# Embedding gathers released by other steps of the matrix engine, in a pairwise-interaction kernel

**Profile.** One profiled execution on the slowest core, in us unless ns is written; L12 is line 12 of the kernel. 1 busy time (PEld: TensorE's weight loads), 2 busy tenths in 40 slices (PEclk: granted clock), 3 DMA queues, 4 the chain that ended last, 5 costly groups with the idle time before them and its releaser, 6 DMA issues.

```text
span 416.3 us, 13815 instructions
## 1 busy us (share of the span) xinstructions
PE 373.6 (90%) x4656; PEld 282.4 (68%) x4656; DVE 350.1 (84%) x447; ACT 320.7 (77%) x2951; POOL 241.8 (58%) x260
## 2 busy tenths in 40 slices
PE   0284789999899998999899998999899998999987
PEld 0163467687687777677687776777677876768766
DVE  0158898999889997999979997999979998999962
ACT  1127887779967997779967997779976997779982
POOL 5767777776656774666746774667646775620000
PEclk9999999999999999999999999999999999999999
DMA  3576671111101110111101111111111111100000
GB/s 85 176 225 194 215 215 32 27 28 23 28 18 24 28 28 18 26 26 27 25 18 25 26 28 20 26 23 28 24 22 21 29 24 24 23 16 2 2 2 0
DMA packets 14565, 19.28 MB, mean 46 GB/s; under 512 B 7192, under 2 KB 7840, under 8 KB 14496
## 3 DMA queue, kind: packets, MB, share of 16 engines
q0 software_dynamic: 8192, 8.40, 10.1%
q1 hardware_dynamic: 6304, 10.00, 7.7%
HBM read 18.39 MB, written 0.00 MB: 44 GB/s over the span
## 4 chain that ended last, share of the span: by engine, by line
PE 41%; ACT 36%; DVE 12%; issue 5%; POOL 3%; DMA 2%; DVEq 0%
ACT prod_s L350 33%; PE side_ps L556 11%; PE u_ps L541 10%; PE u_ps L534 9%; DVE prod_s L450 6%; DVE prod_t L429 4%; POOL emb L307 3%; PE side_ps L590 3%; PE u_ps L524 3%; PE u_ps L507 2%; ACT h_t L364 2%; DVE h L460 1%; DMA emb<-tbl,ids_sb 1%; PE u_ps L617 1%; ACT h_t L370 1%
## 5 line engine op out<-in xcount | busy, mean ns | idle before, releaser
L350 ACT ACTIVATE prod_s<-prod_s 128x64 f32<-128x64 f32 x1440 | 301.2, 426 | 87.1 <-DVE prod_s L450 87.1
L307 POOL DMA_INDIRECT emb<-tbl,ids_sb x256 | 241.6, 944 | 127.2 <-PE u_ps L541 57.7
L350 ACT ACTIVATION_READ_ACCUMULATOR prod_s<-prod_s 128x1 f32 x1440 | 288.8, 340 | 0.0
L429 DVE TENSOR_TENSOR prod_t<-u_ps,emb_t 128x1024 f32<-128x1024 f32 x128 | 155.6, 1215 | 3.9 <-PE u_ps L534 3.9
L450 DVE TENSOR_TENSOR prod_s<-u_ps,emb 128x1024 f32<-128x1024 f32 (+3 forms) x160 | 137.1, 898 | 24.7 <-PE u_ps L541 24.0
L534 PEld LDWEIGHTS u_ps<-emb_t,k_sb 64*128 64x128 f32 x2048 | 128.7, 192 | 29.3 <-issue 16.0
L534 PE MATMUL u_ps<-emb_t,k_sb 64*128 64x128 f32 x2048 | 133.8, 279 | 3.9 <-DVE prod_t L429 2.1
L541 PE MATMUL u_ps<-k_sb,emb_t 64*128 64x512 f32 (+3 forms) x640 | 117.3, 485 | 7.2 <-DVE emb_t L416 6.9
L541 PEld LDWEIGHTS u_ps<-k_sb,emb_t 64*128 64x128 f32 x640 | 51.3, 188 | 33.2 <-issue 24.3
L556 PE MATMUL side_ps<-prod_t,pick_sb 128*32 128x256 f32 x1024 | 63.3, 382 | 8.6 <-ACT y_row L378 8.5
L556 PEld LDWEIGHTS side_ps<-prod_t,pick_sb 128*32 128x32 f32 x1024 | 32.0, 109 | 27.9 <-ACT y_row L378 9.8
(11 more groups left out here) (26 smaller groups left out, 56.9 us busy)
## 6 DMA issues: line engine op xcount, KB each, us to landing
k_sb<-k_pairs SPq DMA_DIRECT2D x15, 512.0 KB, 4.4
emb<-tbl,ids_sb POOLq DMA_INDIRECT x256, 2.6
w_sb<-w SPq DMA_DIRECT2D x1, 1024.0 KB
w_sb<-w SPq DMA_DIRECT2D x1, 512.0 KB
k_sb<-k_pairs SPq DMA_DIRECT2D x1, 256.0 KB
h<-dense SPq DMA_DIRECT2D x8, 8.0 KB
out<-y_row SPq DMA_DIRECT2D x8, 0.5 KB
ids_sb<-ids SPq DMA_DIRECT2D x1, 112.0 KB, 2.5
```

The costliest lines, as they stand in the source:

```text
L307: nc.gpsimd.indirect_dma_start(emb[t % EMBS][:, f * EMBED:(f + 1) * EMBED], None, tables[f], bass.IndirectOffsetOnAxis(ap=ids_sb[:, t, f:f ...
L350: done = nc.scalar.activation(slot, slot, ACT.Copy, accum_out=acc_ps[:, t % 2, column:column + 1])
L429: done = nc.vector.tensor_tensor(prod_t[at % TRING][:].rearrange("p (h x) -> p h x", h=HALVES), u, low.unsqueeze(1).to_broadcast([P, HALVE ...
```

**Starting point.**

| | before |
|---|---|
| median of 3 runs | 419.63 us |
| the profiled execution: its own time, its span | 418.12 us, 416.3 us |
| PE busy | 373.6 us (90%) |
| DVE busy | 350.1 us (84%) |
| ACT busy | 320.7 us (77%) |
| POOL busy, of which the 256 gathers (944 ns each) | 241.8 us (58%), 241.6 us |
| granted clock of PE, mean | 0.996 |
| share of the chain that ended last: PE, ACT, DVE | 41%, 36%, 12% |

**Computes.**

```python
e = jnp.stack([tbl_0[ids[:, 0]], ..., tbl_31[ids[:, 31]]], axis=1)     # 1024 x 32 x 64
p = e[:, ROW_IDX]; q = e[:, COL_IDX]                                   # the 496 pairs i < j
z = jnp.einsum('bne,hne,bnh->bn', p, kernel, q)                        # kernel 64 x 496 x 64
h = jnp.concatenate([z, dense_ctx], axis=1)
h = jnp.maximum(h @ W_top1 + b_top1, 0.0)                              # 512 -> 512
h = jnp.maximum(h @ W_top2 + b_top2, 0.0)                              # 512 -> 256
return h @ W_top3                                                      # 256 -> 1
```

**Change tried.** Every gather from the second tile on is tied to another step of PE. The early ones of a tile start with block 11 of the tile before instead of block 6, and the last one waits for block 10 instead of block 6. The steps are no longer one block each: some are a single pick (`("pick", n)` is the n-th turned block's) or a quarter of the MLP's first two layers (`("mlp", n)`, with a semaphore `mlp_step` of its own), and some blocks have no gather. In the first tile the gathers 24 to 31 wait for one slot each, the last for block 13 instead of 7. The early turn moves from after block 26 to after block 28.

```diff
-GATHER_AT = list(range(6, NB))
-OWN_GATHER_AT = list(range(FIELDS - len(GATHER_AT)))
-FIRST_GATHERS = {16: ("turn", 0, 1), 18: ("u", 0, 2), 20: ("turn", 0, 2), 23: ("u", 0, 4), 24: ("u", 0, 5),
-                 27: ("u", 0, 6), 29: ("turn", 0, 3), 31: ("u", 0, 7)}
+GATHER_AT = [
+    ("u", 11), ("u", 13), ("mlp", 2), ("u", 14), ("u", 15), ("u", 17), ("u", 18), ("mlp", 3), ("u", 19), ("u", 20),
+    ("u", 22), ("u", 23), ("pick", 1), ("u", 24), ("u", 25), ("pick", 4), ("pick", 7), ("u", 27), ("u", 29),
+    ("u", 30), ("pick", 10)]
+OWN_GATHER_AT = [
+    ("u", 0), ("u", 2), ("u", 3), ("u", 4), ("pick", 12), ("pick", 15), ("u", 6), ("u", 7), ("u", 9), ("mlp", 0),
+    ("u", 10)]
+FIRST_GATHERS = {16: ("turn", 0, 1), 18: ("u", 0, 2), 20: ("turn", 0, 2), 23: ("u", 0, 4), 24: ("u", 0, 6),
+                 25: ("u", 0, 7), 26: ("u", 0, 8), 27: ("u", 0, 9), 28: ("u", 0, 10), 29: ("u", 0, 11),
+                 30: ("u", 0, 12), 31: ("u", 0, 13)}
...
+def gather_step(t, f):
+
+    early = f < len(GATHER_AT)
+    tile, step = (t - 1, GATHER_AT[f]) if early else (t, OWN_GATHER_AT[f - len(GATHER_AT)])
+    if tile == 0 and step[0] == "mlp":
+
+        step = ("u", MLP_STEPS_AT[step[1]])
+    return tile, step
+
+
 def gather_at(t, f):
 
-    early = f < len(GATHER_AT)
-    return (t - 1) * NB + GATHER_AT[f] if early else t * NB + OWN_GATHER_AT[f - len(GATHER_AT)]
+    tile, (kind, at) = gather_step(t, f)
+    if kind == "pick":
+        at = PICKS_AT[at // PORTION]
+    if kind == "mlp":
+        at = MLP_STEPS_AT[at]
+    return tile * NB + at
...
-EARLY_TURN_AT = 26
+EARLY_TURN_AT = 28
...
+PICKS_AT = [SUMS_AT, LATE_SUMS_AT, SPREAD_AT, LATE_SPREAD_AT]
+MLP_STEPS_AT = [HIDDEN1_AT, HIDDEN1_AT, LATE_HIDDEN1_AT, HIDDEN2_AT]
...
                     if t > 0:
-                        pool.wait_ge(slot_filled, used(*divmod(gather_at(t, f), NB)))
+                        tile, (kind, at) = gather_step(t, f)
+                        if kind == "u":
+                            pool.wait_ge(slot_filled, used(tile, at))
+                        elif kind == "pick":
+                            of = tile - 1 if at >= 3 * PORTION else tile
+                            pool.wait_ge(picked, of * NT + at + 1)
+                        else:
+                            pool.wait_ge(mlp_step, (tile - 1) * len(MLP_STEPS_AT) + at + 1)
...
-                if portion == 1:
-                    done.then_inc(mlp_mm, 1)
+                    if m == 3:
+                        done.then_inc(mlp_mm, 1)
+                    else:
+                        done.then_inc(mlp_step, 1)
...
-                done.then_inc(mlp_mm, 1)
+                    if m == 1:
+                        done.then_inc(mlp_mm, 1)
+                    else:
+                        done.then_inc(mlp_step, 1)
```

More of the change, by code:

```diff
@@ L268, in build @@
         mlp_mm = sem("mlp_mm")
+        mlp_step = sem("mlp_step")
         logit_mm = sem("logit_mm")
```

**After the run.** Change in run time: +0.4%.

The change made the kernel slower by 0.4%: 420.79 us (median of 17 runs, 419.38 to 421.97) against 419.36 us for the kernel before in the same comparison (17 runs, 417.61 to 419.94), a ratio of 1.004 with a 95% interval of 1.0026 to 1.0053. The profiled execution of the kernel after took 420.11 us, with a span of 418.3 us.

A forecast was written before the change was run, and what follows sets the result against it. Each tile of 47.4 us was taken as bound by PE, then ACT's row sums, and the first tile by DVE and the turns' round trips. Savings under 0.7 us over seven tiles summed to about 0: 419.5 us, range 417.8 to 421.5.

The forecast's parts named there:

- The early turn moves and PE's sum stays, so the move costs nothing: From the second tile on: the 0.64 us turn moves behind blocks 27 and 28; PE's sum stays, DVE returns in time.
- Neither stage waits for a gather, so there is little to gain from spacing them: From the second tile on: neither PE's nor ACT's stage waits for landings; 0 to 0.1 us saved a tile.
- The landings become tight, with 0.3 us left: Before the early turn: last gather landed at 116.5, turn starting at 116.82; about 0.7 us left at block 5's turn.
- The first tile loses nothing: First tile: chain is DVE and the turns' round trips; the last eight gathers still land before their turns.
- the likeliest case: Whole kernel: no change, 419.5 us, chance 0.48.
- the slower outcome: Whole kernel: landing margin missed by 0.3 us a tile and 1 us in the first, about 422 us; slower, chance 0.27.

**Why the prediction of no change was wrong.**

**Main cause.** The change moves the early turn (the transposes for the next tile, 0.5 to 0.64 us of PE) from ahead of block 27 to behind block 28. PE's blocks and turns share three PSUM slots in a fixed order, so this move changes whose slot block 30 inherits: no longer block 27's but block 28's, the diagonal one. DVE needs 1.23 us for that product, no more than for its others, but PE now has only a turn and one block to do between filling block 28 and wanting its slot back, where before it had two blocks (1.73 and 0.92 us) between filling block 27 and wanting that slot. PE waits 0.24 us in each tile that has an early turn, seven of them, in the part of the tile where PE is on the critical chain, and 7 x 0.24 gives 1.7 us of the 1.8 us that the seven tiles lost. With the turn's move alone in the kernel before, the time was 420.81 us against 419.52 (ratio 1.0037), within noise the measured loss of 0.4%. With DVE's product of block 28 cut to half and everything else as in the kernel after, the time was 418.75 us against 419.37 for the kernel before, and PE's blocks 29 and 30 took 1.84 us again instead of 2.08.

**The early turn moves and PE's sum stays, so the move costs nothing: this step failed.** The prediction summed PE's durations, which do stay (0.14 us less on the turn, 0.15 us more on block 27), and looked at DVE only for whether it would be back in time for the next tile. That part held: DVE still idled 0.24 us before block 0. It did not follow the slots one by one through the new order, where the move costs 0.24 us a tile. The numbers for it were in the trace: the diagonal block's product takes 1.2 us on DVE after PE has filled it, plus about 0.1 us on either side for the signals (0.05 until DVE starts, 0.11 until PE's weight load), 1.39 us in all, from 117.49 to 118.88 us in the tile looked at. PE has a turn of 0.50 us and a block of about 0.9 us to do in that time, and would have loaded block 30's weights at about 118.66 us, before the last of these matmuls are through; they came 0.22 us later. The two figures are so near each other that only a count to the tenth shows the wait.

**Neither stage waits for a gather, so there is little to gain from spacing them: right.** PE's wait until gathers are issued went from 11.0 us (26 times) to 10.1 us (21 times), and no tile got shorter by it. With the early turn after block 28, six tiles of seven took 47.62 or 47.63 us with the old gathers and 47.64 or 47.65 us with the new ones, and the whole 420.81 and 420.79 us. Forecast was a gain of 0 to 0.1 us a tile.

**The landings become tight, with 0.3 us left: the direction was right, the size was not, and it was not what made the kernel slower.** This was the prediction's way to a slower time, about 422 us. It added 0.94 us for the last gather and 2.6 us for its landing. But a landing is counted from the gather's start: with the turn put back after block 26, GpSimd's gather and the DMA both start at 116.11 us, and the field is there 2.75 us later. So the 0.94 us were counted twice; counted once, they leave about 1.2 us. (The price was also added short: seven times 0.3 us and 1 us on 419.5 us are 422.6 us.) What ate into this margin was the scatter of the landings. By the landing records of the trace after, the last field of the early turn landed 2.4 to 3.3 us after its gather's start, and PE began the turn 0.2 to 1.2 us after that, so no turn outside the first tile waited. With the turn put back after block 26 under the new gathers every tile waited and the kernel took 431.24 us, with 1.8 us of standing in one tile looked at. With the turn after block 27, and the last field's gather moved a step earlier to suit, some tiles still waited and the kernel took 422.08 us. So the turn had to move for the later gathers, and its move is what cost.

**The first tile loses nothing: right within its scatter.** PE's first late picks (its second group of sums, ahead of the blocks looked at here) start at 65.00 us, against 64.83 before; with the old gathers and the turn moved to after block 27 or 28 they started at 65.22 and 66.09 us.

The range of 417.8 to 421.5 us held the measured 420.79 us, but the likeliest case was no change, and the slower outcome was given 0.27 for a reason that was not the one at work.

**What to carry to other kernels.**

When a use of a rotating buffer is moved, write out the new order of uses and ask of each one whose slot it now takes and how long that slot's reader needs; a move that leaves every engine's sum as it was can still leave a reader of usual length (here 1.23 us) too short a stretch of the producer's work. The count must be exact: with the turn one block later still (after block 29), a count that was one place off forecast some 8 us of loss, where most tiles stayed at 47.64 us. A change that makes something else necessary (here later gathers and so a later turn) is worth as much as the two together, and each should be timed alone.

**What was not expected of the hardware.**

A wait between two like blocks need not show as idle time: 0.24 us in each tile stood only in the length of a group of 32 matmuls (2.08 us instead of 1.84). Gathers' landings also scatter enough to matter at a margin of some tenths, 2.5 us in the median, but 3.4 and 4.4 us in two tiles that had to wait: with the turn after block 27 and the new gathers, tiles of one execution took from 47.44 to 48.77 us, where with the old gathers all seven took 47.43 or 47.44.
